# One tap of a depthwise convolution on GpSimd instead of VectorE

## The edit

Tap 0 leaves VectorE. For each half GpSimd multiplies four chunks of `xr` with their weights, broadcast along the tokens, into a new tile `tap`, and adds `tap` to `xc` once ScalarE's tap 3 is there. This stands in GpSimd's slots 5 and 9, behind the attention's product of that slot. VectorE keeps taps 1 and 2 and waits for GpSimd's addition; the second half's tap 1 moves from slot 9 to slot 10, so that slot 9 holds no taps any more, and slot 10 holds eight where it held four. The diff shows GpSimd's, ScalarE's and VectorE's programs in this order.

```diff
+        tap = sb("tap", [P, 4, T])
...
             def inner(s, m):
+                if s in (5, 9):
+                    hh = s // 4 - 1
+                    c4 = slice(4 * hh, 4 * hh + 4)
+                    pool.wait_ge(s_ta, m * 2 + hh)
+                    pool.wait_ge(*emptied(f"xr{hh}", m))
+                    nc.gpsimd.tensor_tensor(tap[:], xr[:, c4, 0:T], cvec[:, c4, 0:1].to_broadcast([P, 4, T]), ALU.mult).then_inc(s_tp, 1)
+                    pool.wait_ge(s_tp, m * 2 + hh + 1)
+                    pool.wait_ge(s_c3, m * 2 + hh + 1)
+                    nc.gpsimd.tensor_tensor(xc[:, c4], xc[:, c4], tap[:], ALU.add).then_inc(s_ta, 1)
...
                 if s in (8, 11):
-                    act.wait_ge(s_cv, m * 24 + 12 * hh + 12)
+                    act.wait_ge(s_cv, m * 16 + 8 * hh + 8)
...
-                for k, hh in {5: [(0, 0)], 7: [(1, 0), (2, 0)], 9: [(0, 1), (1, 1)], 10: [(2, 1)]}.get(s, []):
-                    dve.wait_ge(s_c3, m * 2 + hh + 1)
+                for k, hh in {7: [(1, 0), (2, 0)], 10: [(1, 1), (2, 1)]}.get(s, []):
+                    dve.wait_ge(s_ta, m * 2 + hh + 1)
                     for c in range(4 * hh, 4 * hh + 4):
-                        if k:
-                            dve.wait_ge(s_cv, m * 24 + 12 * hh + 4 * (k - 1) + c % 4 + 1)
+                        if k == 2:
+                            dve.wait_ge(s_cv, m * 16 + 8 * hh + c % 4 + 1)
                         nc.vector.scalar_tensor_tensor(out=xc[:, c, :], in0=xr[:, c, k:k + T], scalar=cvec[:, c, k:k + 1],
                                                        in1=xc[:, c, :], op0=ALU.mult, op1=ALU.add).then_inc(s_cv, 1)
```

More of the change, by code:

```diff
@@ L192, in build @@
         s_c3 = sem("conv_tap3_ready")
+        s_tp = sem("conv_tap0_multiplied")
+        s_ta = sem("conv_tap0_added")
         s_cv = sem("conv_step_done")
```

## What the kernel has to compute

```python
xr, gate = jnp.split(x @ W_in.T, 2, axis=-1)
xr = xr + t_emb[:, None, :]                     # 1024 channels
xc = conv_general_dilated(xr^T, W_conv, padding=[(3, 0)], feature_group_count=1024) + b_conv   # 4 taps per channel
xc = jax.nn.silu(xc)
mu, var = xc.mean(-1), xc.var(-1)
xn = (xc - mu) / jnp.sqrt(var + 1e-05) * ln_g + ln_b
Bm, Cm, dt = jnp.split(xn @ W_xproj.T, 3, axis=-1)
...
h = jnp.clip(h * ad[:, :, None] + bd[:, :, None] * xt[:, None, :], -10.0, 10.0)   # a scan over 128 tokens
yt = jnp.einsum('bd,bdh->bh', ct, h)
...
return (y + D * xn) * jax.nn.silu(gate) @ W_out.T
```

## Baseline

| what | value |
|---|---|
| median of 3 runs | 2245.18 us |
| profiled execution | 2244.72 us, span 2242.9 us |
| TensorE (PE) busy | 1960.3 us, 87% |
| VectorE (DVE) busy | 1683.2 us, 75% |
| ScalarE (ACT) busy | 1158.1 us, 52% |
| GpSimd (POOL) busy | 560.0 us, 25% |
| granted TensorE clock, mean | 0.947 |
| taps 0 to 2 on VectorE (L684) | 768 instructions, 261.3 us, mean 406 ns, median 342 ns |

### Profiler output for the unedited kernel

The page is one execution under the profiler, slowest core; times in us unless marked ns, Lnnn a source line. Parts: engine busy times, 40 slices in busy tenths (PEclk is TensorE's granted clock), DMA queues, the critical chain, the costliest instruction groups (busy, mean ns, idle before and its releaser), DMA issues.

```text
span 2242.9 us, 36862 instructions
## 1 busy us (share of the span) xinstructions
PE 1960.3 (87%) x13872; PEld 1364.0 (61%) x13872; DVE 1683.2 (75%) x2838; ACT 1158.1 (52%) x2411; POOL 560.0 (25%) x486
## 2 busy tenths in 40 slices
PE   8687888889999999999999999999999977676776
PEld 7577777776666666666666666666667642222222
DVE  0355546568889888888888888888888787777674
ACT  2133334336666555555555666566556554555543
POOL 0111121122322333222222222332232222212121
PEclk9998999899999999999999999999999998888888
DMA  6010011137676767677776666676766678999995
GB/s 253 29 34 30 30 56 32 30 80 195 185 197 181 192 179 191 178 190 189 189 186 176 190 174 181 185 199 185 193 179 186 173 200 220 241 242 237 230 237 143
DMA packets 127873, 369.97 MB, mean 165 GB/s; under 512 B 27072, under 2 KB 28096, under 8 KB 126800
## 3 DMA queue, kind: packets, MB, share of 16 engines
q1 hardware_dynamic: 127696, 367.61, 61.6%
HBM read 333.21 MB, written 34.34 MB: 164 GB/s over the span
## 4 chain that ended last, share of the span: by engine, by line
PE 56%; issue 18%; DVE 14%; ACT 8%; POOL 3%; DMA 1%; SPq 0%; POOLq 0%; ACTq 0%; DVEq 0%
PE pi L800 18%; PE pa L800 10%; PE pa L923 8%; PE pa L807 5%; DVE ring L599 5%; PE py L896 4%; PE ps L793 4%; DVE xc L684 4%; PE ps L877 2%; ACT xc L476 2%; ACT prob L457 2%; PE ps L848 2%; PE ps L825 2%; PE pa L781 2%; DVE x_t L653 1%
## 5 line engine op out<-in xcount | busy, mean ns | idle before, releaser
L599 DVE CUSTOM_DVE_ANT_0 ring<-ring,xb,top 128x1024 f32<-128x1024 f32 x512 | 734.4, 1434 | 55.5 <-ACT xb L432 44.5
L432 ACT ACTIVATE xb<-xb,bq 128x1024 f32<-128x1024 f32 x512 | 585.9, 1146 | 316.9 <-DMA xb<-xn_d 273.0
L896 PE MATMUL py<-ring,c_bd 128*32 128x512 f32 x2048 | 278.4, 666 | 125.8 <-DVE ring L599 125.8
L800 PE MATMUL pi<-xn_t,w 128*128 128x128 f32 x2048 | 266.4, 294 | 27.0 <-DVE xn_t L622 24.8
L800 PEld LDWEIGHTS pi<-xn_t,w 128*128 128x128 f32 x2048 | 261.7, 210 | 40.2 <-DVE xn_t L622 27.5
L355 POOL TENSOR_TENSOR prob<-prob,rinv 128x512 f32<-128x512 f32 x128 | 134.2, 1052 | 600.4 <-DVE rinv L646 600.4
L684 DVE SCALAR_TENSOR_TENSOR xc<-xr,cvec,xc 128x128 f32<-128x128 f32 x768 | 261.3, 406 | 0.5 <-ACT xc L476 0.5
L923 PE MATMUL pa<-w_out,z_t 128*128 128x512 f32 x512 | 247.9, 632 | 0.2 <-ACT z_t L436 0.2
L896 PEld LDWEIGHTS py<-ring,c_bd 128*32 128x32 f32 x2048 | 57.6, 115 | 268.7 <-issue 177.3
L457 ACT ACTIVATE prob<-ps,nmax 128x128 f32<-128x128 f32 x512 | 177.7, 356 | 2.3 <-DVE nmax L641 2.3
L923 PEld LDWEIGHTS pa<-w_out,z_t 128*128 128x128 f32 x512 | 99.9, 205 | 125.4 <-issue 125.4
(11 more groups left out here) (126 smaller groups left out, 2955.2 us busy)
## 6 DMA issues: line engine op xcount, KB each, us to landing
xb<-xn_d SPq DMA_DIRECT2D x512, 512.0 KB, 5.5
xn_d<-xn_tok SPq DMA_DIRECT2D x128, 128.0 KB
zb<-xn_d SPq DMA_DIRECT2D x32, 512.0 KB, 5.3
x_tok<-in_x SPq DMA_DIRECT2D x32, 256.0 KB, 2.6
s_res<-in_cond SPq DMA_DIRECT2D x32, 256.0 KB, 4.4
s_res<-in_x_t SPq DMA_DIRECT2D x32, 256.0 KB, 8.1
x_d<-thg SPq DMA_DIRECT2D x128, 64.0 KB
x_o<-x_d SPq DMA_DIRECT2D x32, 256.0 KB, 4.8
```

The source lines that it names most:

```text
L432: nc.scalar.activation(xb[buf][:], xb[buf][:], ACT.Copy, scale=bq[e % 2][:, s:s + 1]).then_inc(s_u, 1)
L599: nc.vector._custom_dve(bass.dve_ops.TENSOR_ADD_SAT, out=ring[:, entry(j, s), :], in0=ring[:, entry(j, s - 1), :], in1=xb[step % XBUF][:], ...
L800: last = nc.tensor.matmul(bank[BANK[name]][:, P * m:P * m + P], weights[:, k, col + P * m:col + P * m + P], src[:, k, :], start=(k == 0), ...
L896: last = nc.tensor.matmul(py[32 * col:32 * col + 32, H * half:H * half + H], c_bd[j % 2][:, s, :], ring[:, entry(j, s), H * half:H * half ...
```

## Expected

In the scan stage TensorE was taken as nearly always busy, its one real gap ended by VectorE's prob_t copy. 2245 us plus 14 (23 iterations of 0.6) and 4 (before the scan) gave 2263; predicted 2262, range 2249 to 2278.

## On the chip

New time over old: 1.0108, so slower.

The changed kernel takes 2268.49 us, median of 4 runs (2266.58 to 2271.74), against 2243.73 us for the kernel before in the same comparison: ratio 1.0108, 95% interval 1.0086 to 1.0131. It is 24.8 us slower.

What follows compares the result with a forecast made beforehand.

Steps and rivals of the forecast that it cites:

- GpSimd eats VectorE's slack: Scan stage, slot 9: GpSimd's new product (1.05 us) and addition (1.27) eat VectorE's slack before the gate, 0.76 us per operation.
- Eight taps behind a gate that waits for ScalarE, + 0.2 us at best: Second gate, scan stage: at most 0.9 us won before it, four more taps behind cost 1.1; best + 0.2 per iteration.
- + 0.6 us per iteration in the scan stage: Scan stage, VectorE up to the prob_t copy: taps plus GpSimd's interference, + 0.6 us in 23 iterations, + 14 us.
- Its way to a faster kernel: Scan stage: GpSimd's work falls into VectorE's idle time, prob's product leaves the taps; 0.56 us shorter, 2232 us; faster 0.11.
- + 4 us before the scan: Nine iterations before the scan: GpSimd's addition meets the scaling of vT, which releases the u product; + 0.5 us each.

## Review

### Why the forecast of a slower kernel was right, and what it missed

The forecast was 2262 us (2249 to 2278), slower; measured were 2268.5 us against 2243.7.

**Main cause.** In the scan stage VectorE runs without a pause from the silu of the first half (the instruction that finishes that activation) to the copies of `prob_t`, the transposed attention weights, for which TensorE waits. In this stretch GpSimd's product slowed the silu from 0.69 to 1.39 us and its addition slowed a scan step from 1.34 to 2.29 us, 1.65 us in sum; four taps less gave back 1.05. So `prob_t` is ready 0.6 us later in each iteration. A kernel that had the old taps and only a VectorE memset there, which made TensorE 0.60 us later, took 2267.2 us: this delay alone gives the loss. A little more than half of the loss is the delay itself, the rest TensorE's clock, below.

**GpSimd eats VectorE's slack: right.** The forecast said that removing the eight taps in front of the second gate could win at most the 0.9 us by which that gate began after ScalarE's `thg` was ready, and that GpSimd's new work would eat of this. Counted from the silu, the gate came only 0.44 us earlier, 0.50 us after `thg` was ready. I had priced a meeting with GpSimd at 0.76 us from four taps that took 1.89 us instead of 1.13. The two new meetings cost 0.70 and 0.95. Without GpSimd's work on the second half (its tap 0 left out) both instructions were back at 0.69 and 1.34 us, and the kernel took 2251.8 us; 16.7 us hang on that work. In the Trainium skill, "SBUF — State Buffer", section "Who interferes with whom", a VectorE instruction with two inputs in SBUF contends with a GpSimd instruction that reads SBUF; the shared ports are an exclusive lock, and the order of issue decides which of the two blocks. The trace agrees in the main: silu and scan step have two such inputs and began after GpSimd's operation, and they end 0.55 and 1.08 us after it, so most, though not all, of their 0.69 and 1.34 us lay behind it.

**Eight taps behind a gate that waits for ScalarE, + 0.2 us at best: right, and not what bound.** The forecast set the 0.9 us that could be won before the gate against four more taps behind it, 1.1 us. With GpSimd's work on the second half out, VectorE did wait 1.12 us for ScalarE before the gate, and iterations were 0.15 us longer than before. But with that work in place VectorE came to the gate later than ScalarE, and moving tap 1 back in front of the gate changed nothing: 2268.1 us. Either obstacle hides the other. With both taken away the kernel took 2204.8 us; with GpSimd's work removed alone it stayed 7.5 us slower than before.

**+ 0.6 us per iteration in the scan stage: right, in part by luck.** Long iterations went from 60.64 to 60.71 us to 61.24 to 61.31, short ones from 59.07 to 59.67. But the 0.6 was set by judgement and not worked out: the forecast's own prices, two meetings of 0.76 us less four taps of 0.27, give 0.4. Its way to a faster kernel, in which GpSimd's product of `prob` no longer meets the taps behind the gate, did not come about: the product began 0.16 us after the taps in both kernels, and the eight taps took 2.94 us, 1.05 more than the four.

**+ 4 us before the scan: wrong.** I let GpSimd's addition slow the scaling of vT (`xn_t`), which releases TensorE there. Seven iterations before the scan took 310.6 us before (167.78 to 478.39) and 310.0 after (166.76 to 476.74). The scaling, which reads one operand from PSUM, took 0.68 us with the addition running beside it, and the silu lost only 0.10 us. Timeline of VectorE and GpSimd in the changed kernel:

```profile
348.22 0.79 DVE L701 SCALAR_TENSOR_TENSOR xc<-th,xc 128x512 f32<-128x512 f32 x1 [1.88 <-ACT th L495]
...
348.54 1.59 POOL L371 TENSOR_TENSOR xc<-xc,tap 128x512 f32<-128x512 f32 x1
348.93 0.68 DVE L634 TENSOR_TENSOR xn_t<-ps,table 128x512 f32<-128x512 f32 x1
```

**The missing term: TensorE's clock.** After the wait for `prob_t`, before the transposes of `xc`, TensorE went on at 1.2 GHz for a while in some iterations (granted clock 0.79 over 8 us) and stayed at 2.4 GHz in others (1.00); the former are 1.6 us longer. Before it was 11 of 19 iterations, after it 17. Over these 19 iterations the sum is 19 x 0.6 = 11.4 us for the delay and 6 x 1.6 = 9.6 us for the clock, 21.0 of the measured 21.1. The two iterations behind them add 4.4 us, the start and the drain give back 1.1 and 2.5; together 21.9, the difference of the two profiled spans (2264.8 - 2242.9). So the forecast's nearness is luck as well: it held 4 us that did not come and none of the clock's 9.6. I had read only one of the two lengths in the old trace and taken it for the period. The memset kernel also had 17 long iterations, so the clock's part follows from the delay and not from GpSimd.

**What TensorE waited for in one iteration, and how often its clock fell.** Each run's recorded waits from the second gate matmuls to the transposes of `xc`:

| kernel | waits, us | long iterations of 19 | time, us |
|---|---|---|---|
| no GpSimd on the second half, tap 1 in slot 9 | 1.80 | 0 | 2204.8 |
| before | 0.36 + 2.26 | 11 | 2243.7 |
| no GpSimd on the second half, tap 1 in slot 10 | 0.52 + 2.26 | 12 | 2251.8 |
| changed | 0.23 + 0.47 + 2.26 | 17 | 2268.5 |
| before with a memset | 0.96 + 2.26 | 17 | 2267.2 |

The changed kernel's waits sum to less than the memset kernel's although both put the transposes 0.6 us later: there a part of the delay lies in longer steps between the starts of matmuls and is recorded as no wait. Why one iteration of the kernel before keeps the clock and its neighbour, with the same two waits, loses it stays open.

### What to carry to other kernels

Work moved from VectorE to GpSimd is worth what VectorE saves in the stretch that ends a wait of the bottleneck, less what it loses there beside GpSimd: here 1.05 us saved and 1.65 lost, while the same move in a stretch with slack (the first half) cost and gave nothing, 2244.9 us. Look for the stretch in which the engine runs without a pause up to that wait, and look for a place outside it for GpSimd's work; no run here found one for the second half. With that work left out and tap 1 in its old slot the kernel took 2204.8 us, an estimate from that one run of what such a place could give at best. Before a per-iteration sum is made, compare the lengths of many iterations: two kinds of iteration are a second term, and a small delay can change how many there are of each.

### What the runs showed of the hardware that was not expected

- VectorE is not slowed by every GpSimd operation: the scaling of vT (PSUM and one SBUF operand) took 0.68 us with and without the addition beside it, before the scan.
- The loss goes both ways, and in these meetings the one that began later lost most: GpSimd's product of the first half, started 0.22 us behind a scan step, took 2.01 us instead of 1.04 while the scan step kept its 1.33. In the second half the product began 0.20 us ahead of the silu and kept its 1.04 us, and the silu took 1.39 instead of 0.69.
- A delay of 0.6 us cost 1.1 us per iteration on average (60.0 to 61.1 us over the 19), because the lower TensorE clock came in 17 of them instead of 11; 0.9 us the other way took it away altogether.
